# A second buffer for h0's rows, and another order of the first norm's work on DVE and GpSimd

### What does this kernel compute?

```python
h = batchnorm(relu(frames5(x) @ W.T + b))        # over all 32 x 121 rows
# attention sublayer, for each of the 32 sequences
n = layernorm(h)                                 # the first norm
s = q(n) @ k(n).T / sqrt(16) + column_bias(edges)
h = h + softmax(s) @ v(n) @ o_w.T + o_b
# top-1 of 8 experts, 128 -> 512 -> 128
n = layernorm(h)                                 # the second norm
e = argmax(n @ Wr + br)                          # one expert has weight 1
h = h + relu(n @ W1[e] + b1[e]) @ W2[e] + b2[e]
```

### What does the change do?

The tile h0k gets two buffers, chosen by the pair's parity, and ScalarE's copy into it waits for the biased rows of the pair two before, no longer of the pair just before. DVE computes the first norm's sums of squares in the same even step, but right behind the addition that makes qm, where before they were behind the second norm's squares. GpSimd does both scalings to xn in the even step, behind that step's scatter and ahead of rstd2; before, the variance, the root and one scaling were in the even step ahead of the scatter, and the other scaling with the biased rows in the odd step. The biased rows stay in the odd step, ahead of its scatter.

```diff
--- before.py
+++ after.py
@@ -130,7 +130,7 @@
         bias_pad = sb("bias_pad", [128, H * HB])
 
         h0T = sb("h0T", [128, PL])
-        h0k = sb("h0k", [128, 2, WX])
+        h0k = sb("h0k", [128, 2, 2, WX])
         sq1 = sb("sq1", [128, 2, D])
         sq2 = sb("sq2", [128, 2, D])
         ss1 = sb("ss1", [128, 2])
@@ -337,7 +337,7 @@
             pool.indirect_dma_start(attr[0:L, :], None, edge_attr, bass.IndirectOffsetOnAxis(last_i[0:L, 0:1], 0),
                                     bounds_check=NEDGE - 1, oob_is_err=False).then_inc(l_attr, 16)
 
-            def norm1_first(p):
+            def norm1(p):
 
                 pool.wait_ge(s_sq1, 2 * p + 2)
                 pool.tensor_scalar(var1[0:L, :], ss1[0:L, :], 1.0 / D, EPS, ALU.mult, ALU.add).then_inc(s_v1, 1)
@@ -348,13 +348,14 @@
                 if p > 0:
                     pool.wait_ge(s_xn_T, p)
                 pool.wait_ge(s_r1, p + 1)
-                pool.tensor_scalar(xn[0:L, 0, :], h0k[0:L, 0, E:E + D], rs1[0:L, 0:1], 0.0, ALU.mult, ALU.add).then_inc(s_xn, 1)
-
-            def norm1_second(p):
-
-                pool.tensor_scalar(xn[0:L, 1, :], h0k[0:L, 1, E:E + D], rs1[0:L, 1:2], 0.0, ALU.mult, ALU.add).then_inc(s_xn, 1)
+                pool.tensor_scalar(xn[0:L, 0, :], h0k[0:L, p % 2, 0, E:E + D], rs1[0:L, 0:1], 0.0, ALU.mult, ALU.add).then_inc(s_xn, 1)
+
+                pool.tensor_scalar(xn[0:L, 1, :], h0k[0:L, p % 2, 1, E:E + D], rs1[0:L, 1:2], 0.0, ALU.mult, ALU.add).then_inc(s_xn, 1)
+
+            def biased_rows(p):
+
                 pool.wait_ge(a_ob, 1)
-                pool.tensor_tensor(rows[0:L, 2 * p:2 * p + 2, 0:WX], h0k[0:L, :, :],
+                pool.tensor_tensor(rows[0:L, 2 * p:2 * p + 2, 0:WX], h0k[0:L, p % 2, :, :],
                                    ob_bc[0:L, :].unsqueeze(1).to_broadcast([L, 2, WX]), ALU.add).then_inc(s_h0b, 1)
 
             def rstd2(b):
@@ -376,20 +377,20 @@
 
             pool.wait_ge(s_rowid, 1)
             for q in range(3):
-                norm1_first(q)
-                norm1_second(q)
+                norm1(q)
+                biased_rows(q)
             done = 0
             for t in range(STEPS):
                 p = t // 2
                 if t == 8:
                     pool.wait_ge(d_pads, 32)
-                if t % 2 == 0 and t > 0 and p + 2 < NP:
-                    norm1_first(p + 2)
                 if t % 2 == 1 and t > 1 and p + 2 < NP:
-                    norm1_second(p + 2)
+                    biased_rows(p + 2)
                 while done < B and scatter_step(done) <= t and done <= t - 8:
                     scatter_rows(done)
                     done += 1
+                if t % 2 == 0 and t > 0 and p + 2 < NP:
+                    norm1(p + 2)
                 if has(t, 4):
                     rstd2(t - 4)
             for b in range(done, B):
@@ -434,9 +435,9 @@
 
             def h0_copy(p, bank):
                 act.wait_ge(s_h0, p + 1)
-                if p > 0:
-                    act.wait_ge(s_h0b, p)
-                act.activation(h0k[0:L, :, :], bank[0:L, 0:2 * WX].rearrange("p (k d) -> p k d", k=2),
+                if p > 1:
+                    act.wait_ge(s_h0b, p - 1)
+                act.activation(h0k[0:L, p % 2, :, :], bank[0:L, 0:2 * WX].rearrange("p (k d) -> p k d", k=2),
                                ACT.Identity).then_inc(s_h0k, 1)
 
             def xT_copy(p, bank):
@@ -632,7 +633,7 @@
                     dve.wait_ge(s_v1, p)
                     dve.wait_ge(s_sq1, 2 * p)
                 for k in range(2):
-                    dve.scalar_tensor_tensor(out=sq1[0:L, k, :], in0=h0k[0:L, k, E:E + D], scalar=1.0, in1=h0k[0:L, k, E:E + D],
+                    dve.scalar_tensor_tensor(out=sq1[0:L, k, :], in0=h0k[0:L, p % 2, k, E:E + D], scalar=1.0, in1=h0k[0:L, p % 2, k, E:E + D],
                                              op0=ALU.mult, op1=ALU.mult, accum_out=ss1[0:L, k:k + 1]).then_inc(s_sq1, 1)
 
             dve.wait_ge(a_vbo, 1)
@@ -731,6 +732,8 @@
                     dve.wait_ge(s_nT, t + 1)
                     dve.tensor_tensor(qm[:, :, :], qT[:, p % 2, :, t % 2 * L:t % 2 * L + L],
                                       psU[:, 0:L].unsqueeze(1).to_broadcast([128, 2, L]), ALU.add).then_inc(s_qm, 1)
+                if even and p >= 1 and p + 2 < NP:
+                    squares1(p + 2)
                 if not even and p + 1 < NP:
                     k_copy(p + 1)
                 if has(t, 4):
@@ -756,8 +759,6 @@
                         dve.wait_ge(s_v2, b - 3)
                     dve.scalar_tensor_tensor(out=sq2[0:L, b % 2, :], in0=rows[0:L, b, E:E + D], scalar=1.0, in1=rows[0:L, b, E:E + D],
                                              op0=ALU.mult, op1=ALU.mult, accum_out=ss2[0:L, b % 4:b % 4 + 1]).then_inc(s_sq2, 1)
-                if even and p >= 1 and p + 2 < NP:
-                    squares1(p + 2)
                 for g in range(NG):
                     if ranked(g) - 1 == t:
                         expert_max(g)
```

### What did one profiled run look like?

One profiled execution on the slowest core, in us unless ns is written; L12 is line 12 of the kernel. 1 busy time (PEld: TensorE's weight loads), 2 busy tenths in 40 slices (PEclk: granted clock), 3 DMA queues, 4 the chain that ended last, 5 costly groups with the idle time before them and its releaser, 6 DMA issues.

```text
span 382.9 us, 9019 instructions
## 1 busy us (share of the span) xinstructions
PE 275.7 (72%) x2851; PEld 229.0 (60%) x2851; DVE 189.8 (50%) x722; ACT 163.8 (43%) x395; POOL 141.5 (37%) x256
## 2 busy tenths in 40 slices
PE   4884778668849495584949467797631899999990
PEld 4563656445637373473737355575421899999990
DVE  4893255437336262533525262478545355566650
ACT  4831335443434233242523233454310577777750
POOL 6006220333151424514151442443653155555551
PEclk9985799899688776958776695889555699999995
DMA  3103970000000100000000000011112333434310
GB/s 84 57 2 116 322 213 3 2 0 3 2 13 15 28 2 26 16 14 16 15 26 2 26 9 19 15 33 32 46 40 66 98 93 93 115 90 121 98 32 0
DMA packets 15374, 19.14 MB, mean 50 GB/s; under 512 B 4007, under 2 KB 11467, under 8 KB 15328
## 3 DMA queue, kind: packets, MB, share of 16 engines
q1 hardware_dynamic: 11888, 12.15, 11.4%
q0 software_dynamic: 3296, 6.00, 5.3%
q10 hardware_dynamic: 144, 0.41, 0.4%
HBM read 10.58 MB, written 8.47 MB: 50 GB/s over the span
## 4 chain that ended last, share of the span: by engine, by line
PE 42%; POOL 20%; issue 19%; DVE 8%; ACT 5%; DMA 2%; POOLq 1%; SPq 1%; DVEq 0%; ACTq 0%
PE psB L904 7%; PE psS L1083 6%; POOL region_d L374 6%; POOL out L402 4%; PE psS L920 3%; PE psO L1094 3%; PE psO L1038 3%; ACT qT L451 3%; POOL rs L347 3%; PE psU L1094 3%; POOL rows L357 3%; PE psU L1020 2%; PE psS L930 2%; PE psB L910 2%; PE psB L893 2%
## 5 line engine op out<-in xcount | busy, mean ns | idle before, releaser
L904 PE MATMUL psB<-xT,kwT 128*128 128x242 f32 x64 | 26.8, 564 | 56.1 <-ACT qT L451 56.1
L402 POOL DMA_INDIRECT out<-y_out,sidx x38 | 36.9, 971 | 46.2 <-issue 30.6
L904 PEld LDWEIGHTS psB<-xT,kwT 128*128 128x128 f32 x64 | 16.1, 277 | 60.1 <-ACT qT L451 58.5
L720 DVE TENSOR_REDUCE nmax<-psS 121x8 f32<-121x968 f32 x32 | 37.3, 1166 | 27.1 <-PE psS L930 25.9
L1083 PE MATMUL psS<-xgT,W_tile 128*128 128x128 f32 x304 | 41.9, 283 | 0.0
L833 DVE TENSOR_SCALAR hT<-psS,b1T 128x128 f32<-128x128 f32 x76 | 23.2, 347 | 34.2 <-PE psS L1083 34.2
L374 POOL DMA_INDIRECT region_d<-rows,pos x32 | 34.6, 1081 | 11.8 <-issue 11.0
L1083 PEld LDWEIGHTS psS<-xgT,W_tile 128*128 128x128 f32 x304 | 38.6, 199 | 0.0
L439 ACT ACTIVATE h0k<-psB 121x274 f32<-121x274 f32 x15 | 6.0, 399 | 69.4 <-POOL rows L357 68.1
L363 POOL TENSOR_SCALAR var<-ss 121x1 f32<-121x1 f32 x32 | 6.2, 195 | 75.5 <-DVE sq L757 75.1
L732 DVE TENSOR_TENSOR qm<-qT,psU 128x242 f32<-128x242 f32 x32 | 13.0, 406 | 41.5 <-PE psU L1030 41.5
(11 more groups left out here) (222 smaller groups left out, 630.4 us busy)
## 6 DMA issues: line engine op xcount, KB each, us to landing
xg<-region_d SPq DMA_DIRECT2D x38, 129.0 KB
W_sb<-in_L_ffn_W SPq DMA_DIRECT2D x1, 2048.0 KB, 9.1
region_d<-pads SPq DMA_DIRECT2D x1, 1032.0 KB, 7.9
region_d<-pads SPq DMA_DIRECT2D x1, 903.0 KB, 10.1
out<-y_out,sidx POOLq DMA_INDIRECT x38
b_bc<-in_L_ffn_b SPq DMA_DIRECT2D x1, 512.0 KB, 5.1
region_d<-rows,pos POOLq DMA_INDIRECT x32
xs<-in_x ACTq DMA_DIRECT2D x1, 402.5 KB, 3.8
```

Source lines behind the costliest of these rows:

```text
L402: pool.indirect_dma_start(out, bass.IndirectOffsetOnAxis(sidx[:, s:s + 1], 0), y_out[:, u, :], None, bounds_check=N - 1, oob_is_err=False) ...
L720: dve.tensor_reduce(nmax[0:L, :].rearrange("p (j c) -> p j c", c=HB)[:, :, HD + 1:HD + 3], score_half(0), AX.X, ALU.max, negate=True).then ...
L904: return pe.matmul(bank[:, g * PL:(g + 1) * PL], w[:, g * 128:(g + 1) * 128], xT[:, p % 2, :], start=True, stop=True)
```

### What were the times without the change?

| what | value |
|---|---|
| median of the timed runs | 385.92 us (385.31 to 390.0) |
| the profiled execution's own time | 384.6 us |
| its span in the trace | 382.9 us |
| mean granted TensorE clock | 0.811 |
| TensorE matmuls busy | 275.7 us (72%) |
| DVE busy | 189.8 us (50%) |
| ScalarE busy | 163.8 us (43%) |
| GpSimd busy | 141.5 us (37%) |
| chain that ended last | PE 42%, POOL 20%, issue 19%, DVE 8%, ACT 5% |

### What happened to the run time?

The kernel now needs 19.6% less time.

| | before | after |
|---|---|---|
| median of the timed runs | 387.96 us (385.31 to 390.56) | 311.71 us (310.31 to 314.42) |
| ratio | | 0.804, 95% interval 0.796 to 0.813 |
| span of the profiled execution | 382.9 us | 309.6 us |
| mean granted TensorE clock | 0.811 | 0.898 |
| TensorE matmuls busy | 275.7 us (72%) | 249.8 us (81%) |

The account below looks back on a forecast made before the run. Bound between prologue and expert stage: a loop over the engines, TensorE in its middle. Eleven pairs at 12.0 us save 43.9 of 175.9 us, plus 1.4 for the next pair: 385.9 - 45 = 341 us, 8 in 10 between 331 and 354.

Parts of the forecast that it names:

- The buffer: ScalarE's h0 copy waits 68.1 us for GpSimd's biased rows, idling TensorE's K projection 56.1 us; a second buffer removes this wait.
- The order: In even steps, the new order adds squares (about 0.75 us) before DVE's normalisation and GpSimd's full first norm before the factor.
- the pair of 13.4 us: The pair from 236.97 to 250.37 us before the change, read as having the first norm but no h0 copy.
- The size of a pair: Each of eleven pairs from step 4 to step 26 was to fall from 16.0 to 12.0 us.
- The floor: 9.8 us, the pair from 250.37 to 260.17 with neither first norm nor h0 copy; a recurrence as much as TensorE work.
- The norm ahead of the factor: GpSimd's full first norm before the second norm's factor in even steps: about 2.0 us, of which about 0.7 unhidden.
- The squares ahead of DVE's normalisation: First norm's squares placed before DVE's normalisation in even steps, about 0.75 us.
- What is left of the 2.2: h0's transposes and stretches at a lowered clock, included in the 12.0 us pair without a size of their own.
- The clock: Stretches at a lowered clock, counted with h0's transposes inside the 12.0 us pair; no separate size given.
- The route by which the kernel could have ended slower: Full norm ahead of the factor holds TensorE over 4.3 us longer in each of 13 pairs; say 395 us; slower: 0.01.

### Why was the prediction wrong in size and right in direction?

The main cause of the 76 us is that GpSimd's program order held TensorE back in every pair in two ways. The biased rows came late, and with one buffer the copy of h0 waited for them; and the second norm's factor came late, behind the squares, half a first norm and mostly a scatter. The change removed the first wait and most of the second delay. With the second buffer alone the kernel took 348.0 us, 38 us off; with the new order alone 352.7 us, 33 us off; with both 311.7 us. So the order is worth 33 us without the buffer and 36 us with it, but not by the same wait. With one buffer it makes the biased rows earlier, and TensorE's K projection waits 30.6 us in place of 56.1. With two buffers it makes the factor earlier, and TensorE waits 12.1 us for the transposed output in place of 34.6. That the two savings nearly add up (71 of 74 us) is therefore no proof that they are independent.

The buffer. The prediction said that ScalarE's copy of h0 waited for GpSimd's biased rows and held the Q copy and TensorE's K projection, and that a second buffer would end this. That held: the copy's wait on the biased rows went from 68.1 us to nothing, and the K projection's from 56.1 us to 0.0. By the Trainium skill's page "Perfetto Trace Analysis", section "Optimization Strategy", the same gap repeating on the engine that should be saturated can mean too few buffers. The trace before agrees: TensorE idles before the K projection in each odd step from 70 to 232 us, 3.6 to 3.7 us in the pairs at 70 to 98 us and up to 5.7 us later.

The order. This is the step whose sign was wrong. The prediction treated the new order as two charges laid into the even step, the squares with 0.75 us and the norm ahead of the second norm's factor with 0.7 us: 1.45 us in each of eleven pairs, about 16 us of loss. With the buffers in, the order gained 36 us. The prediction never asked what stood ahead of that factor in the kernel before: the late squares, half a first norm and a scatter. Their delay was in the trace, mostly hidden behind the longer wait: the factor's first instruction came 3.8 us after the sum it needed, and comes 1.0 us after it now. It was even in the open in the pair of 13.4 us that the prediction read as "the first norm but no h0 copy": TensorE waited 2.75 us there for the transposed output, which hangs on the late factor, and the pair took 9.2 us after. With the buffers alone this delay showed itself everywhere: TensorE waited 34.6 us for the transposed output, against 12.1 us with the full change. With only the norm put back ahead of the scatter the kernel took 334.7 us, with only the squares put back 324.4. That the forecast was not further off is luck: its floor came from a pair without a first norm, where the factor is not late, so the sum took the delay away without naming it.

The size of a pair. This is the term of the sum that failed. The prediction took 12.0 us for each of eleven pairs, and they took 9.87, which is 23 of the 29 us that it was off; the next pair, 9.24 in place of 12.0, is 3 more. The 12.0 was a floor of 9.8 plus 2.2, and the parts came out so:

- The floor. 9.8 us was read from one pair without a first norm. Its first scores took 1.18 us where the same group took 0.70 elsewhere: it had begun at the lower of TensorE's two clock levels. The same pair took 187.66 - 178.31 = 9.35 us after. It also has the ranking of rows by expert, which only every second pair has: after, pairs with it took 10.09 us and pairs without it 9.23. Six of the eleven pairs are of the shorter kind, another 0.5 us in the mean that the floor was too high.
- The norm ahead of the factor, 0.7 us. This was about right: with the norm put behind the factor a pair took 9.31 in place of 9.87 us in the mean, so it costs 0.56, and the kernel took 305.5 us. The cost lies in the pairs without the ranking, 0.7 us (9.23 to 8.55); in those with it, it is below 0.1.
- The squares ahead of DVE's normalisation, 0.75 us. They occupy DVE for 0.5 us (153.09 to 153.60 us in the step looked at). Their cost was not measured by itself. With the norm off the factor's way, a pair with the ranking took 10.03 us with the squares, the first norm and h0's transposes, and 9.66 us in the one pair that has none of these, so together they cost no more than about 0.4 us there. In the step looked at, in the changed kernel, the squares held nothing up: DVE's normalised output was done at 154.11 us and TensorE took it up at 155.28 us, without a wait, since its scores came first.
- What is left of the 2.2, 0.75 us for the transposes of h0 and the lowered clock. A pair with these transposes took 9.23 us (149.75 to 158.98) and one without 9.24 (169.07 to 178.31). The lowered clock cost 1.4 us in each of two pairs of the eleven (10.7 and 10.6 us at 0.84), 0.25 in the mean.

The clock. The prediction kept a charge for a lowered clock and did not see how far the clock would rise once the waits were gone. In the loop the same matmuls were busy 148.5 us at a granted clock of 0.80 before and 122.3 us at 0.98 after. That this counts for the time, and is not only a companion, was shown by making TensorE do useless matmuls in the waits of the kernel before: at a granted clock of 0.94 in the loop it took 372.3 us in place of 386.1, while ScalarE's wait for its buffer stayed as long. So about 14 us of what the waits cost, at least, came from slow matmuls behind them. How much more there would be with the waits wholly filled was not tried. By the Trainium skill's page "TensorE: Matmul & The Clock Gate", section "Part 1: The HAM clock gate", the lower clock is the default and activity releases it; the trace agrees: the K projection, right behind the wait, took 564 ns a matmul in the mean before and 385 ns after.

The route by which the kernel could have ended slower, the whole norm holding the factor over 4.3 us longer a pair, did not come about: the factor came closer behind its sum, by 2.8 us in the nine even steps with a scatter and by 1.1 us in three others.

### What carries over to other kernels?

When a wait goes away, look for the delay that it hid: take each value that a later step needs and measure from the end of what it needs to the start of what makes it, in the engine that does both. An engine that is busy 37% of the time, as GpSimd was here, can hold up a loop, if in its program order long work that nobody waits for (a scatter) stands ahead of short work that everybody waits for (a factor of 121 numbers). Read a floor from a stretch at the clock that the changed kernel will have, and from more than one kind of iteration, since here every second pair was 0.9 us longer. Look at the granted clock behind each idle stretch of TensorE: where it falls, the stretch costs twice, as itself and as the slow matmuls behind it.

### What did the runs show of the hardware that was not expected?

42.7 us of extra, useless matmuls (3.28 us in each of 13 odd steps) made a kernel 14 us faster, since the granted clock in the loop rose from 0.80 to 0.94. The groups show the two levels: the scores' sixteen matmuls took 0.70 us at the upper and 1.18 us at the lower.

What a delay costs depends on whether the clock falls with it. With the norm ahead of the scatter the factor was 1.35 us later in nine pairs, 12 us in all; the kernel took 23 us longer, and the loop's granted clock was 0.88 in place of 0.98. With the squares put back the factor was 1.5 us later in twelve pairs, 18 us in all; the kernel took 13 us longer, and the loop's granted clock was 0.95. Why the clock fell further in the first of the two was not tested.
